# Graph layers with layer norm: square roots and half or all of the last scaling on ScalarE in three of six stages

### Which function is being tuned?

```python
def _layernorm(x, axis=-1, eps=1e-05):
    m = jnp.mean(x, axis=axis, keepdims=True)
    v = jnp.var(x, axis=axis, keepdims=True)
    return (x - m) / jnp.sqrt(v + eps)

# first layer (stage L0)
out = jax.nn.relu(x @ Wl + bl + agg @ Wr + br)
norm = jnp.linalg.norm(out, axis=1, keepdims=True) + 1e-06
x = _layernorm(x + out / norm)
...
# third layer (stage L2)
x = _layernorm(x + x @ w_self.T + b_self + mean_neigh @ w_neigh.T + b_neigh)
...
# fourth layer, last convolution (stage CV3)
x = _layernorm(x + _gcn_conv(h, src, dst, deg_isqrt, W3, b3, n))
```

### What was edited?

In L0, L2 and CV3 ScalarE takes the square root of the variance plus epsilon (`deviation`), and VectorE its reciprocal (`rstd_known`), in place of an addition on VectorE and a power on GpSimd. In L0 ScalarE also takes the row norm's root. The last scaling of the layer norm goes to ScalarE for two of the four rows in L0 and L2, and for all four in CV3. In L0 and L2 VectorE's step loses the addition of epsilon; in L2 the shift follows the reciprocal and its product directly; in all three it stands ahead of the residual. The result is complete when both counters, `result` and `result_act`, have come.

```diff
-PAIR = {L0: (4, 6), L1: (7, 9)}
+PAIR = {L1: (7, 9)}
...
+        def after_result(eng, ph, k):
+
+            if ph != CV3:
+                after(eng, "result", ph, k)
+            if ph in (L0, L2):
+                alone(eng)
+            if ph in (L0, L2, CV3):
+                after(eng, "result_act", ph, k)
...
-                    j = k.back(LEAD)
-                    if ph == L0:
-                        if j.back(4).exists() or j.back(6).exists():
-                            power(ph, j)
-                    elif j.back(4).exists():
-                        power(ph, j.back(4))
+                    j = k.back(LEAD + 4)
+                    if ph in (CV1, CV2) and j.exists():
+                        power(ph, j)
...
+                if ph == L0:
+                    after(act, "squared", ph, k)
+                    nc.scalar.activation(root_n[:, k.slot, :], pow_in[:, k.slot, 0:A], ACT.Sqrt).then_inc(stage["norm_root"], 1)
+
+            def deviation(ph, k):
+
+                after(act, "aggr", ph, k)
+                nc.scalar.activation(sigma[:, k.slot, :], mv[:, k.slot, :, 1], ACT.Sqrt, bias=eps_ln[:, 0:1]
+                                     ).then_inc(stage["deviation"], 1)
+
+            ON_ACT = {L0: (2, 3), L2: (2, 3), CV3: (0, 1, 2, 3)}
+
+            def finish(ph, k):
+
+                after(act, "shifted", ph, k)
+                after_stores(act, ph, k.back(R))
+                if ph == L0:
+                    after(act, "summed", ph, k.back(R))
+                rs_ = rsd if ph == L2 else rs
+                for a in ON_ACT[ph]:
+                    last = nc.scalar.activation(sub(result_of(ph, k), a), sub(res_of(ph, k), a), ACT.Identity,
+                                                bias=nb[:, k.slot, a:a + 1], scale=rs_[:, k.slot, a:a + 1])
+                last.then_inc(stage["result_act"], 1)
...
             def dense(ph):
                 def step(k):
+                    if ph in NORMED and k.back(FINAL[ph]).exists():
+                        deviation(ph, k.back(FINAL[ph]))
                     if k.exists():
                         scale_sum(ph, k)
...
                     if k.back(1).exists():
                         turned_out(ph, k.back(1))
+                    if ph in NORMED and k.back(FINAL[ph]).exists():
+                        finish(ph, k.back(FINAL[ph]))
...
+            def rstd_known(ph, k):
+
+                after(dve, "deviation", ph, k)
+                V.reciprocal(rs[:, k.slot, :], sigma[:, k.slot, :]).then_inc(stage["rstd_known"], 1)
...
-                for a in range(A):
+                for a in range(2 if ph in (L0, L2) else A):
...
                     if j.exists():
-                        after_power(dve, L0, j, 1)
-                        shift(L0, j, mv, rstd(L0, j), nb)
-                    if late.exists():
-                        variance_eps(L0, late, mv, 1)
+                        rstd_known(L0, j)
+                        after(dve, "rstd_known", L0, j)
+                        shift(L0, j, mv, rs[:, j.slot, :], nb)
                     if early.exists():
                         residual_scaled(L0, early)
...
                     if ph == CV3 and early.exists():
                         residual_unscaled(early)
-                    if j.exists():
+                    if ph == L2 and j.exists():
                         finish(ph, j)
```

More of the change, by code:

```diff
@@ L62 @@
     "squared": (L0, CV1, CV2),
-    "powered": ALL,
+    "powered": (L1, CV1, CV2),
+    "norm_root": (L0,),
+    "deviation": (L0, L2, CV3),
     "norm_eps": (L0, CV1, CV2),
@@ L69 @@
     "aggr": (L0, L1, L2, CV3),
-    "var_eps": (L0, L1, L2, CV3),
+    "var_eps": (L1,),
+    "rstd_known": (L0, L2, CV3),
     "rstd_dis": (L2,),
@@ L73 @@
     "gelued": (CV1, CV2),
-    "result": ALL,
+    "result": (L0, L1, L2, CV1, CV2),
+    "result_act": (L0, L2, CV3),
     "summed": (L0,),
@@ L277, in build @@
         rsd = sb("rsd", [P, R, A])
+        root_n = sb("root_n", [P, R, A])
+        sigma = sb("sigma", [P, R, A])
+        rs = sb("rs", [P, R, A])
+        eps_ln = sb("eps_ln", [P, 1])
         nb = sb("nb", [P, R, A])
@@ L488, in store_result @@
             def store_result(ph, k):
-                after(sp, "result", ph, k)
+                after_result(sp, ph, k)
                 alone(sp)
@@ L535, in _ @@
             pool.memset(inv_n[:, :], 1.0 / N)
+            pool.memset(eps_ln[:, :], LN_EPS)
             pool.memset(powers[:, 0, :], 0.5)
@@ L875, in column_sums @@
             def column_sums(k):
-                after(pe, "result", L0, k)
+                after_result(pe, L0, k)
                 w = inv_n[:, 1:2] if k.last() else inv_n[:, 0:1]
@@ L1067, in squares @@
                     rows = r[:, k.s3, :]
-                room = k.back(-PAIR[L0][0]).slot if ph == L0 else k.slot
                 for a in range(A):
                     last = nc.scalar.activation(junk_sq[:, k.two, a, :], sub(rows, a), ACT.Square,
-                                                accum_out=pow_in[:, room, a:a + 1])
+                                                accum_out=pow_in[:, k.slot, a:a + 1])
                 last.then_inc(stage["squared"], 1)
+                if ph == L0:
[16 more added lines that the diff above has]
+                last.then_inc(stage["result_act"], 1)
             def keep_product(k):
                 after(act, "product", L2, k)
-                after(act, "result", L2, k.back(R))
+                after_result(act, L2, k.back(R))
                 nc.scalar.copy(res_of(L2, k), product_bank(L2, k)[:, :]).then_inc(stage["residual"], 1)
@@ L1095, in step @@
                         turned_out(ph, k.back(1))
+                    if ph in NORMED and k.back(FINAL[ph]).exists():
+                        finish(ph, k.back(FINAL[ph]))
                 if ph in (CV1, CV2):
                     nc.scalar.preload_act_table(ACT.Gelu)
+                else:
+                    nc.scalar.preload_act_table(ACT.Sqrt)
                 steps(act, step, FINAL[ph] + DEPTH)
@@ L1515, in norm_eps @@
             def norm_eps(ph, k):
-                after_power(dve, ph, k, 0)
-                V.tensor_scalar(nrm_e[:, k.slot, :], rstd(ph, k, 0), NORM_EPS[ph], None, ALU.add).then_inc(stage["norm_eps"], 1)
+                if ph == L0:
+                    after(dve, "norm_root", ph, k)
+                    norm = root_n[:, k.slot, :]
+                else:
+                    after_power(dve, ph, k, 0)
+                    norm = rstd(ph, k, 0)
+                V.tensor_scalar(nrm_e[:, k.slot, :], norm, NORM_EPS[ph], None, ALU.add).then_inc(stage["norm_eps"], 1)
+            def rstd_known(ph, k):
+                after(dve, "deviation", ph, k)
+                V.reciprocal(rs[:, k.slot, :], sigma[:, k.slot, :]).then_inc(stage["rstd_known"], 1)
             def norm_inv(ph, k):
@@ L1535, in residual_scaled @@
                     after(dve, "squared", ph, k)
-                    after(dve, "result", ph, k.back(R))
+                    after_result(dve, ph, k.back(R))
                     rows = r[:, k.s3, :]
@@ L1555, in residual_unscaled @@
                 after(dve, "product", CV3, k)
-                after(dve, "result", CV3, k.back(R))
+                after_result(dve, CV3, k.back(R))
                 for a in range(A):
@@ L1572, in finish @@
                 after_stores(dve, ph, k.back(span(ph)))
-                for a in range(A):
+                for a in range(2 if ph in (L0, L2) else A):
                     if ph in NORMED:
-                        rs_ = rsd[:, k.slot, a:a + 1] if ph == L2 else rstd(ph, k)[:, a:a + 1]
+                        if ph == L1:
+                            rs_ = rstd(ph, k)[:, a:a + 1]
+                        else:
+                            rs_ = (rsd if ph == L2 else rs)[:, k.slot, a:a + 1]
                         last = V.tensor_scalar(sub(result_of(ph, k), a), sub(res_of(ph, k), a), rs_,
@@ L1621, in step @@
                     if j.exists():
-                        after_power(dve, ph, j, 1)
+                        rstd_known(ph, j)
+                        after(dve, "rstd_known", ph, j)
                         if ph == L2:
-                            V.tensor_tensor(rsd[:, j.slot, :], rstd(ph, j), scale_all[:, bass.ds(j.b * A, A), 2],
+                            V.tensor_tensor(rsd[:, j.slot, :], rs[:, j.slot, :], scale_all[:, bass.ds(j.b * A, A), 2],
                                             ALU.mult).then_inc(stage["rstd_dis"], 1)
-                        else:
[L1628 to L1633, removed]
+                            after(dve, "rstd_dis", ph, j)
+                            shift(ph, j, mv, rsd[:, j.slot, :], nb)
+                        else:
+                            shift(ph, j, mv, rs[:, j.slot, :], nb)
                     if ph == CV3 and early.exists():
                         residual_unscaled(early)
-                    if j.exists():
+                    if ph == L2 and j.exists():
```

### What did one profiled run look like?

How to read it: one execution, slowest core, us unless ns; L and a number is a source line. 1 busy time by engine, 2 the same in 40 slices (tenths; PEclk the granted TensorE clock), 3 DMA queues, 4 the chain that set the end, 5 groups by cost and what they waited for, 6 DMA issues and landing times.

```text
span 4242.9 us, 101987 instructions
## 1 busy us (share of the span) xinstructions
PE 3315.4 (78%) x21790; PEld 2641.4 (62%) x21790; DVE 3794.9 (89%) x15635; ACT 2491.6 (59%) x8018; POOL 2826.4 (67%) x2918
## 2 busy tenths in 40 slices
PE   7569579999798888888884999966775777667765
PEld 2234279999655555555553888856665777566665
DVE  8988879999599999999996999868887799899999
ACT  8669557777465555555553555556665777633332
POOL 4000067777488888888875667678887888665654
PEclk9889889999899999999997999979897999898888
DMA  9300145555322222222213666567776899777775
GB/s 362 148 1 0 13 141 166 168 166 167 101 70 86 81 78 81 84 78 81 84 48 98 195 197 197 175 188 245 239 236 210 263 297 294 243 236 219 224 217 173
DMA packets 368988, 673.61 MB, mean 159 GB/s; under 512 B 66028, under 2 KB 70118, under 8 KB 368754
## 3 DMA queue, kind: packets, MB, share of 16 engines
q1 hardware_dynamic: 329746, 593.07, 42.8%
q0 software_dynamic: 39008, 78.21, 7.5%
HBM read 438.49 MB, written 232.57 MB: 158 GB/s over the span
## 4 chain that ended last, share of the span: by engine, by line
DVE 32%; PE 28%; issue 16%; POOL 14%; ACT 4%; DMA 3%; DVEq 2%; POOLq 0%; SPq 0%; ACTq 0%
POOL rows_in L647 7%; DVE arena L1576 6%; POOL pow_out L668 6%; DVE bn L1487 5%; PE bank L871 4%; PE bank L869 4%; ACT arena L1057 3%; PE bank L749 3%; DVE nb L1508 2%; PE bank L851 2%; PE bank L848 2%; PE bank L843 2%; DVE arena L1694 2%; DVE arena L1479 2%; DVE mv L1494 2%
## 5 line engine op out<-in xcount | busy, mean ns | idle before, releaser
L668 POOL TENSOR_TENSOR pow_out<-pow_in,powers 128x4 f32<-128x4 f32 (+1 forms) x592 | 858.4, 1450 | 541.2 <-DVE pow_in L1503 495.6
L647 POOL DMA_INDIRECT rows_in<-y,idx_now x588 | 637.6, 1084 | 143.5 <-issue 108.4
L1048 ACT ACTIVATE arena<-bank,scale_all 128x128 f32<-128x128 f32 x1960 | 560.3, 371 | 284.3 <-PE bank L832 279.2
L832 PE MATMUL bank<-rows_in,arena 128*128 128x128 f32 x3920 | 572.4, 293 | 141.2 <-DMA rows_in<-y,idx_now 107.4
L832 PEld LDWEIGHTS bank<-rows_in,arena 128*128 128x128 f32 x3920 | 518.2, 206 | 170.6 <-issue 168.9
L1057 ACT COPY arena<-bank 128x512 f32<-128x512 f32 x490 | 293.4, 599 | 368.6 <-PE bank L851 368.0
L1576 DVE TENSOR_SCALAR arena<-arena,pow_out,nb 128x128 f32<-128x128 f32 x1176 | 485.2, 478 | 0.1
L871 PE MATMUL bank<-straight,arena 128*128 128x128 f32 x3136 | 482.3, 284 | 0.0
L647 POOL DMA_INDIRECT rows_in<-x,idx_now x392 | 407.0, 1038 | 97.2 <-issue 94.4
L1487 DVE BATCH_NORM_STATS2 bn<-arena 128x6 f32<-128x128 f32 x1960 | 422.9, 276 | 40.3 <-ACT arena L1077 39.5
L871 PEld LDWEIGHTS bank<-straight,arena 128*128 128x128 f32 x3136 | 451.2, 201 | 11.7
(11 more groups left out here) (306 smaller groups left out, 8962.8 us busy)
## 6 DMA issues: line engine op xcount, KB each, us to landing
arena<-y SPq DMA_DIRECT2D x388, 256.0 KB
arena<-spill_even SPq DMA_DIRECT2D x294, 256.0 KB
arena<-spill_odd SPq DMA_DIRECT2D x294, 256.0 KB
y<-arena SPq DMA_DIRECT2D x291, 256.0 KB
x<-arena SPq DMA_DIRECT2D x194, 256.0 KB
arena<-x SPq DMA_DIRECT2D x194, 256.0 KB
spill_even<-arena SPq DMA_DIRECT2D x1, 25344.0 KB, 71.6
spill_odd<-arena SPq DMA_DIRECT2D x1, 25344.0 KB, 138.2
```

The source lines that it names most:

```text
L647: pool.indirect_dma_start(rows_in[:, k.slot, t, :], None, SOURCE[ph], bass.IndirectOffsetOnAxis(ap=idx_now[:, k.slot, t:t + 1], axis=0)).t ...
L668: pool.tensor_tensor(pow_out[:, j.slot, lo:hi], pow_in[:, j.slot, lo:hi], exponents[:, lo:hi], ALU.pow).then_inc(stage["powered"], 1)
L832: last = nc.tensor.matmul(sub(sum_bank(ph, k), a), hot_of(k, a // 2)[:, a % 2 * P:(a % 2 + 1) * P], rows_in[:, k.slot, a // 2, :], start=T ...
L1048: last = nc.scalar.activation(sub(u[:, k.s3, :], a), sub(sum_bank(ph, k), a), ACT.Copy, scale=scale_col(SCALE[ph][0], k, a))
```

### How long did it take before?

| | |
|---|---|
| median of three runs | 4242.94 us (4240.16 to 4245.75) |
| profiled execution | 4244.7 us, span 4242.9 us |
| busy over the span | VectorE (DVE) 89%, TensorE (PE) 78%, GpSimd (POOL) 67%, ScalarE (ACT) 59% |
| L0, 700 to 1000 us | PE 283.73, DVE 286.58, ACT 212.45, POOL 213.82 us busy; DMA 0.56; TensorE clock 1.00 |
| CV3, 3800 to 4000 us | PE 137.92, DVE 186.81, ACT 64.91, POOL 120.68 us busy; DMA 0.74; TensorE clock 0.87 |
| chain of waits, 800 to 830 us | PE lines and ACT's copy L1057 (10.0%), 9.9% issue |
| chain of waits, 2500 to 2512 us | PE lines and ACT's copy L1057 (10.0%), 8.2% issue |
| chain of waits, 4000 to 4015 us | DVE lines, 25.0% issue |

### What happened to the run time?

Change in run time: -2.9%.

The changed kernel takes 4119.9 us (median; 4118.68 to 4121.71), against 4241.55 us for the kernel before in the same runs: ratio 0.9712, 95% interval 0.9695 to 0.9729. The profiled execution has a span of 4118.2 us.

The account below looks back on a forecast made before the run. It took TensorE's loop of transposes, ScalarE's copies and products to bound the first and third layers, and VectorE the last. Sum: 4243 - 83 (last layer) + 15 (first layer) = 4175 us, range 4135 to 4215.

Parts of the forecast that it names:

- the zero for CV1: CV1: the forecast's sum has no term for this stage, so no change in its time.
- CV3's gain: CV3, the last layer: 83 us gained over 98 blocks, 0.85 us a block.
- L0's loss: L0, the first layer: 0 to 0.3 us a block lost, about +15 us over 98 blocks.
- The main cause: CV3: VectorE is the chain, 93% busy, and the scaling, 1.14 us a block, goes off it.
- CV3's term: CV3: a block falls from 5.3 us to 4.4 to 4.5, a gain of 83 us over 98 blocks.
- The step on DMA: CV3: DMA would be over 90% busy, so a block takes 4.4 to 4.5 us, not 4.1 to 4.2.
- the 83: CV3: the gain in us over 98 blocks, at 0.85 us a block.
- a saving put too high: CV3: VectorE does 1.17 us less a block, without scaling and epsilon's addition but with a reciprocal.
- The margin: L0: ScalarE's new work, 0.94 us, 1.2 to 1.5 with waits, just fits its 1.57 us of waiting a block.
- an allowance without a row: L0: 0 to 0.3 us a block taken as lost although the new work just fits, about +15 us.
- L2 stayed the same: L2, the third layer: about 0.9 us more fits ScalarE's idle 2.07 us a block; no change, within 10 us.

### Why the time came out lower than predicted

The prediction was 4175 us, from a gain of 83 us in the last convolution (CV3), a loss of 15 us in the first layer (L0) and nothing elsewhere. The median fell by 122 us, to 4119.9; by stages the profiled executions give CV3 -99.2, CV1 -31.1, L0 +4.3, and the rest +1.3. The step that failed most is the zero for CV1, a stage left out because its work doesn't change: with its loop put back to its old place in VectorE's program, and all else as changed, the kernel took 4152.8 us, which is inside the predicted 4135 to 4215. CV3's gain was put 16 us too low, and L0's loss 11 us too high.

**The main cause was right.** VectorE is the chain of CV3, and most of the gain, 79.5 us by the sum below, comes from its four scalings of a block going to ScalarE. With the scaling put back on VectorE and all else as changed, a block without a stall took 5.16 us instead of 4.24 to 4.32, and CV3 567.1 us instead of 446.4; some 29 of these (18.1 + 11.0 us in its two longest waits "for issue") are stalls for instructions, which came back with the longer loop. With the change in CV3 alone, CV3 took 447.5 us and the kernel 4148.05. Taking the power off GpSimd gave CV3 nothing by itself.

**CV3's term was too small, because an idle time was read as part of the work.** The prediction took 5.3 us for a block and 4.4 to 4.5 after. Without stalls the block went from 5.08 us (in the chain of waits before, VectorE's additions of the own rows enter at 3925.58, 3930.65 and 3935.73) to 4.24 to 4.32 (in VectorE's timeline after, they start at 3952.41, 3956.65 and 3960.97). The rest of the 5.3 was a stall of about 2 us at each turn of VectorE's loop of eight blocks. The row stood in the profile before: 16.2 us idle in 66 blocks, "issue", on the first operation of the loop's body. Its instructions were fetched anew at every turn (57 instruction packets in the stage). Moving the old program by 63 memsets, with no other change, ended the fetches (11 packets) and brought CV3 from 545.6 to 525.9 us. So of the 99.2 us, 19.7 are the fetch and 525.9 - 446.4 = 79.5 the work, against 83 predicted for the work. In the changed kernel CV3's loop, shorter and at another place, isn't fetched again (12 packets).

**The step on DMA failed too, and the 83 came near by luck.** The prediction gave back some 0.3 us a block because DMA would be over 90% busy. It was 85% busy at 277 GB/s, VectorE was 96% busy, and between 3750 and 4050 us no wait for a load is in VectorE's list. VectorE itself saved only 0.8 us and not 1.17, for other reasons. The records of successive instructions overlap: four scalings add up to 1.14 us in the rows, but with the scaling on VectorE the next operation starts 1.03 us after the first of them (3956.73 to 3957.76). From the start of the statistics' last step to that of the residual it takes 0.73 us with the reciprocal (3953.97 to 3954.70) where it took 0.66 before (3931.71 to 3932.37), not 0.03 less. And the operation after the residual starts 1.15 us after it instead of 1.04; why isn't known. So a saving put too high and a cost that didn't come cancelled.

**CV1 was left out, and it gave 31 us.** The prediction summed only over stages whose work changes. Before, GpSimd's power of most blocks fell into VectorE's addition of the own rows and took 2.16 us instead of 1.04; VectorE waited 0.94 us for it and started in the same phase again, so the two engines held each other to 5.27 us a block (the lock). The change shortened VectorE's program, by which CV1's loop came to a place where it is fetched anew at each turn. That is a stall of about 4.2 us in eight blocks, but GpSimd gets ahead in it, the power mostly takes 1.17 us, and the blocks between stalls come every 4.1 us: eight blocks took 37.26 us where 40.05 before. Putting CV1's loop of the changed kernel back to its old place with 104 memsets ended the fetches, brought the 2.16 us powers back, and CV1 took 509.5 us and the kernel 4152.8. Giving the old kernel's CV1 the fetches (63 memsets) freed the power too, and CV1 took 492.5 us. To the loop with its stalls belong 17.4 of the 31.1 us. The other 13.7 were gained in CV1's first blocks, before the first such stall; they went with the 104 memsets too (the 21st power came 128.6 us after CV1's start instead of 113.1), but 63 memsets in the old kernel gave only 1.0 of them. Why the changed kernel's first blocks are free stays open.

**L0's loss was 4.3 us, not 15.** The margin was judged rightly: ScalarE's new work took 1.14 us of its 1.57 us of idle time a block, so TensorE's loop, in which VectorE's scaling is not, kept its 5.5 us, and so the 4.3 us lie outside its steady blocks. The loss put on top of it was an allowance without a row. L0's loop, too, came to be fetched at each turn (60 packets, 14 before), with VectorE stalled 3.6 us in eight blocks, and its block took no longer: such a stall cost nothing where VectorE isn't the limit, about 2 us a turn in CV3, and in CV1 less than nothing. L2 stayed the same, as forecast.

The Trainium skill ("Runtime: NRT & Kernel Launch", section "Instruction fetch mechanics") says that a taken branch to a target outside a window of two 16 KiB pages of 256 instructions forces a fetch and a stall. The stalls at the loop's turn agree, 2.1 to 4.7 us on average. The block size does not: the packets are of 8.1 KB (0.48 MB in 59). The traces record every instruction of VectorE, so the place of a loop can be counted, in blocks of 128 instructions. With 152 memsets CV1's loop of 307 instructions lay at 32.5 to 34.9, in three blocks, and wasn't fetched again (15 packets in the stage); with 63 it lay at 31.8 to 34.2, in four, and was (59). CV3's loop of 342 touched four blocks in the kernel before (57 packets), and with 63 memsets three, 43.1 to 45.8 (11 packets). That rule, three blocks or four, was found from the first runs and foretold both loops of the 63-memset kernel. One loop that ends within a few instructions of a block's edge fits it only if the count starts some four instructions later; then all 49 loops of over 100 instructions in the seven kernels, many of them alike, fit, while with blocks of 256 and a window of two at least three don't. The measurement decides.

### What carries over to other kernels?

Before a block's time is taken as work, take out the idle time on the first operation of the loop's body: "issue" there, once a turn, with instruction packets that recur, was a fetch here, and any edit of the program can remove it or bring it. Read a stage that the change leaves alone too: if an operation shows two durations (1.04 and 2.16 us here), the stage has two paces, and a shift in time can change which one holds. A program of the old work moved by a few tiny instructions tells such an effect from the change's own.

### What was not expected of the hardware?

A loop that stalls about 4.2 us at every turn ran faster than the loop of the same work without the stall, eight blocks in 37.26 us against 40.05, since the stall broke the lock between VectorE and GpSimd. And 63 memsets that do nothing made the kernel before 0.9% faster (ratio 0.991, 0.9887 to 0.9934), while 152 made it 0.5% slower (1.0046, 1.0029 to 1.0063).
